# The last tile of a four-layer kernel: one norm earlier, one product ahead of another, and an end in two halves

## The chip, the cores and the metric

The kernel runs on one core of a Trainium2 chip. The metric is the device time of one execution in microseconds (us). One core has a matrix engine (TensorE, PE in the profile), a vector engine (VectorE, DVE), a scalar engine (ScalarE, ACT), a fourth engine for general work (GpSimd, POOL) and a queue that issues transfers (SyncE, SP). Each runs its own list of instructions in order and waits on semaphores for the others. Matrix products land in PSUM, in eight banks of 128x512 floats; GpSimd reads and writes SBUF only.

## The reference, cut to what matters

```python
x = L0_attn_x                                             # (2, 2048, 128)
x = _layernorm(x + linear_attention(x, Wq, Wk, Wv, Wo, bo))
x = _layernorm(x + int8_linear(x, weight_int8, weight_scale, bias))
x = _layernorm(x + gated_recurrence(x, W, b, ln_w, ln_b))
x = _layernorm(x + mixture_of_experts(x, Wg, W1, W2, W3, Ws1, Ws2, Ws3))

# mixture_of_experts, 8 experts of 176 units and a shared one of 352; w has two nonzero entries a token
h = silu(einsum('tc,ech->eth', xf, W1)) * einsum('tc,ech->eth', xf, W2)
y = einsum('eth,ehc,te->tc', h, W3, w)
y = y + (silu(xf @ Ws1) * (xf @ Ws2)) @ Ws3
```

The change lies in the last part, the mixture of experts and the layer norm behind it.

## The kernel before

The 4,096 tokens are handled in NT = 8 tiles of 512 tokens (four groups of 128, called 0 to 3 here). A first stage does the attention of all tiles. A second stage does the other three layers, with the layers of different tiles interleaved: while the mixture of experts of tile t runs (`moe_tile(t, p)`), the recurrence of tile t+2 and the preparation of tile t+1 are woven into it. In the last tile, t = 7, there is nothing left to weave in except the norm of tile 6. Everything is written out by hand: the order of each engine's list is the order of its code, and there is no scheduler.

The hidden units, 1,760 of them, are handled in NJ = 14 blocks of 128 (block number 2, the last of the shared expert's, has 96), numbered 0 to 13 here by the order in which they run. A product in full precision is done as three products of rounded halves (`product3`): high times high, weight high times data low, weight low times data high. For a block j of tile t the steps are, with the names that the later text uses:

- g(j), u(j): `up(t, p, j)` on TensorE, six products of 128x512 into two PSUM banks, out of `x3T_hi` and `x3T_lo`. u(j) waits until hid(j-2) is done, because that frees its bank.
- silu(j): `block_silu` on ScalarE, in place in the bank of g(j).
- gu(j), hid(j): `block_product` on VectorE, u(j) times the routing weight, then times silu(j).
- hi(j): `block_high` on ScalarE, the rounded high half of hid(j).
- lo(j): `block_low` on GpSimd, hid(j) minus hi(j), for every block but the very last one; lo(13) of the last tile is done by VectorE (`last_low`).
- down(j): `down(t, p, j)` on TensorE, three products that add into the bank `ps_y`. It waits for hi(j) and lo(j) together.

Loop step j of `moe_tile` issues up(j+3) (AHEAD = 3) and then down(j) on TensorE; silu(j+3) and hi(j+2) on ScalarE; gu, hid(j+3) on VectorE; lo(j+2) on GpSimd.

After block 13, `finish` copies `ps_y` to `yT` (ScalarE), turns it in four transposes (TensorE) and adds the residual into `y_moe` (VectorE). `finish_stats` takes statistics and mean and variance of each group of 128 tokens (VectorE). The inverse root is a power of -1/2 on GpSimd (`norm_std`), `shift` is minus the mean times it, and the normed rows are written to `x4`, which SP stores to `out` when all four groups are there. For tiles 0 to 6 this end is done inside the next tile: `finish` at step 2 or 3, the statistics after step 5, then all of the norm's small steps on GpSimd at step 8 (four instructions: variance plus epsilon, minus the mean, power, shift), and the four copies into `x4` on ScalarE, two at step 10 and two at step 11 (`finish_norm`). For tile 7 (`norm_at_once`), VectorE does the variance plus epsilon and the shift and writes groups 2 and 3; ScalarE writes groups 0 and 1.

## Time and profile before

| | us |
|---|---|
| median of 3 runs | 551.31 (550.76 to 551.58) |
| profiled execution | 550.73 |
| its span, first to last instruction | 548.9 |
| TensorE busy in the span | 491.2 |
| VectorE busy | 395.7 |
| ScalarE busy | 323.4 |
| GpSimd busy | 306.5 |

The profiled execution is one execution; its time is 1.8 us above its span (550.73 - 548.9), which lies outside the first and last instruction. The rows of the trace name each instruction by engine, line of the kernel and tiles, with buffer numbers left out, so `hid_lo` is any of its four buffers. A line such as L1471 is that of a helper: `product3` is L1471 to L1473, and the destination tells a down product (`bank<-hid_hi`) from an up product (`<-x3T_hi`).

### The profile page before, as it was taken

What the parts mean: (1) busy time and instruction counts of PE and PEld (TensorE: products, weight loads), DVE (VectorE), ACT (ScalarE), POOL (GpSimd) and SP (SyncE); (2) the same over time, 40 slices, a digit from 0 to 9 for tenths busy, and PEclk for the clock granted to TensorE, in tenths of its full rate; (3) what the DMA queues carried; (4) which work ended last, traced back from release to release, by engine and by line L of the source; (5) the groups of instructions that cost most, each with busy time, mean ns of one, the idle gap of its engine ahead of it and who ended that gap; (6) DMA issues with size and microseconds to landing.
All of it is one profiled execution on the core that took longest, in us unless ns stands there. A gap on an engine that the chain in (4) does not pass through costs nothing.

```text
span 548.9 us, 12742 instructions
## 1 busy us (share of the span) xinstructions
PE 491.2 (89%) x4267; PEld 394.2 (72%) x4267; DVE 395.7 (72%) x1102; ACT 323.4 (59%) x711; POOL 306.5 (56%) x416
## 2 busy tenths in 40 slices
PE   4899999999999675789999999999999999999992
PEld 3688888888888453666877777777777777777781
DVE  2276587687686767567877977887887887788673
ACT  3654665675672234357667667657657756756553
POOL 6844364364374122067577576676676667567562
PEclk9699999999999788789999999999999999999998
DMA  5610000000000000000000000000000000000001
GB/s 147 143 37 2 20 22 3 22 21 3 2 4 4 0 1 2 1 1 0 2 1 1 20 1 1 21 1 2 19 2 1 21 0 2 20 1 20 1 0 41
DMA packets 15063, 8.38 MB, mean 15 GB/s; under 512 B 1587, under 2 KB 14998, under 8 KB 14998
## 3 DMA queue, kind: packets, MB, share of 16 engines
q1 hardware_dynamic: 14998, 7.56, 5.2%
q8 instruction: 35, 0.57, 0.4%
q14 instruction: 30, 0.25, 0.1%
HBM read 5.46 MB, written 2.10 MB: 14 GB/s over the span
## 4 chain that ended last, share of the span: by engine, by line
PE 47%; DVE 19%; issue 14%; POOL 9%; ACT 9%; POOLq 1%; DVEq 0%; DMA 0%; SPq 0%; ACTq 0%
PE bank L1467 7%; PE bank0to L1540 5%; POOL hid_lo L959 4%; PE bank L1557 4%; PE bank0to L1471 4%; PE bank L1582 4%; PE bank L1471 4%; PE bank0to L1473 4%; PE bank0to L1472 4%; PE bank L1473 3%; PE bank L1472 3%; ACT x L579 3%; POOL rstd L918 3%; ACT hid_hi L682 2%; DVE cell L1268 2%
## 5 line engine op out<-in xcount | busy, mean ns | idle before, releaser
L959 POOL TENSOR_TENSOR hid_lo<-hid,hid_hi 128x512 fp32r<-128x512 f32 (+1 forms) x111 | 143.7, 1295 | 102.2 <-ACT hid_hi L682 99.2
L1390 DVE TENSOR_TENSOR gu<-bank0to,w_bc 128x512 f32<-128x512 f32 x88 | 60.6, 689 | 35.4 <-PE bank0to L1473 33.6
L1471 PE MATMUL bank0to<-x3T_hi,w_hi 128*128 128x512 f32 (+1 forms) x192 | 79.6, 415 | 1.6 <-DVE x3T_lo L1320 1.6
L1473 PE MATMUL bank0to<-x3T_hi,w_lo 128*128 128x512 f32 (+1 forms) x192 | 76.7, 400 | 0.0
L1472 PE MATMUL bank0to<-x3T_lo,w_hi 128*128 128x512 f32 (+1 forms) x192 | 76.6, 399 | 0.0
L682 ACT ACTIVATE hid_hi<-hid 128x512 fp32r<-128x512 f32 (+1 forms) x112 | 69.9, 624 | 6.4 <-DVE hid L1398 6.0
L1057 DVE TENSOR_TENSOR scores<-bank0to,causal_half 128x768 f32<-128x768 f32 x32 | 30.6, 956 | 41.8 <-PE bank0to L1540 41.5
L1394 DVE TENSOR_TENSOR hid<-gu,bank0to 128x512 f32<-128x512 f32 x64 | 44.0, 687 | 21.2 <-ACT bank0to L671 19.5
L671 ACT ACTIVATE bank0to<-bank0to 128x512 f32<-128x512 f32 x64 | 37.6, 588 | 31.3 <-PE bank0to L1473 31.2
L1471 PE MATMUL bank<-hid_hi,w_hi 128*128 128x512 f32 (+1 forms) x112 | 45.1, 402 | 1.8 <-POOL hid_lo L959 1.8
L1472 PE MATMUL bank<-hid_lo,w_hi 128*128 128x512 f32 (+1 forms) x112 | 44.3, 396 | 0.0
L1473 PE MATMUL bank<-hid_hi,w_lo 128*128 128x512 f32 (+1 forms) x112 | 44.1, 394 | 0.0
L1471 PEld LDWEIGHTS bank0to<-x3T_hi,w_hi 128*128 128x128 f32 (+1 forms) x192 | 36.4, 190 | 9.3 <-ACT x3T_hi L650 1.9
L1473 PEld LDWEIGHTS bank0to<-x3T_hi,w_lo 128*128 128x128 f32 (+1 forms) x192 | 36.4, 190 | 9.1
L509 ACT ACTIVATE v_own<-v_tok 32x128 f32<-32x128 f32 x128 | 40.5, 316 | 3.0
L1472 PEld LDWEIGHTS bank0to<-x3T_lo,w_hi 128*128 128x128 f32 (+1 forms) x192 | 36.5, 190 | 7.4
L1540 PE MATMUL bank0to<-qT,k_heads 32*128 32x64 f32 (+1 forms) x1024 | 35.8, 277 | 2.1 <-issue 2.1
L1540 PEld LDWEIGHTS bank0to<-qT,k_heads 32*128 32x128 f32 x1024 | 32.3, 190 | 6.9 <-issue 3.9
L918 POOL TENSOR_TENSOR rstd<-var_eps,minus_half 128x4 f32<-128x4 f32 x28 | 30.5, 1091 | 4.5 <-POOL minus L915 0.5
L1582 PE MATMUL bank<-scores,v_own 128*36 128x64 f32 (+1 forms) x1024 | 30.0, 213 | 0.0
L1582 PEld LDWEIGHTS bank<-scores,v_own 128*36 128x36 f32 x1024 | 26.5, 117 | 4.7 <-issue 0.3
L828 POOL TENSOR_SCALAR a_var<-a_mv 128x4 f32<-128x4 f32 x7 | 1.4, 195 | 47.1 <-DVE a_mv L1111 47.1
(229 smaller groups left out, 1177.6 us busy)
## 6 DMA issues: line engine op xcount, KB each, us to landing
x_cur<-in_L_attn_x_dram SPq DMA_DIRECT2D x8, 256.0 KB, 2.9
out_dram<-x SPq DMA_DIRECT2D x8, 256.0 KB, 2.3
w_ff<-in_L_ffn_W_dram SPq DMA_DIRECT2D x2, 704.0 KB, 5.8
w_ff<-in_L_ffn_W_dram SPq DMA_DIRECT2D x8, 88.0 KB, 5.0
w_ff<-in_L_ffn_Ws_dram SPq DMA_DIRECT2D x2, 176.0 KB, 6.3
w_nat<-in_L_attn_W_dram SPq DMA_DIRECT2D x1, 256.0 KB, 3.5
w_raw<-in_L_ffn_weight_int_dram SPq DMA_DIRECT2D x1, 128.0 KB, 3.7
w_ff<-in_L_ffn_Ws_dram SPq DMA_DIRECT2D x1, 128.0 KB, 4.9
```

Source lines behind the costliest of these rows:

```text
L509: nc.scalar.activation(v_own[p][32 * r:32 * r + 32, :, QUADS * b:QUADS * (b + 1), r, 0:D], v_tok[p][32 * b:32 * b + 32, :, r::4, 0:D], ACT ...
L682: nc.scalar.activation(hid_hi[b][0:m], hid[b][0:m], ACT.Copy).then_inc(s["hi_ready"], 1)
L918: nc.gpsimd.tensor_tensor(rstd[k][:], var_eps[k][:], minus_half[:], ALU.pow).then_inc(rs_r[k], 1)
L959: nc.gpsimd.tensor_tensor(hid_lo[b][0:m], hid[b][0:m], hid_hi[b][0:m].bitcast(F32), ALU.subtract)\
L1390: nc.vector.tensor_tensor(gu[j % 2][:], ps_u[j % 2][:], w_bc[p][:], ALU.mult)\
L1394: nc.vector.tensor_tensor(hid[b][:], gu[j % 2][:], ps_g[j % 3][:], ALU.mult)\
L1467: return nc.tensor.transpose(dst, src, ident[0:src.shape[0], 0:src.shape[0]])
L1471: nc.tensor.matmul(o, w1, x_hi, start=first, stop=False)
L1472: nc.tensor.matmul(o, w1, x_lo, start=False, stop=False)
L1473: return nc.tensor.matmul(o, w0, x_hi, start=False, stop=last)
L1540: ins = nc.tensor.matmul(ps_scores[:, g, at:at + span], k_heads[p][rows, 4 * n + b, :, :].rearrange("p r j -> p (r j)"), qT[p][rows, end - ...
L1582: ins = nc.tensor.matmul(ps_numT[rows, end - size:end], v_own[p][:, n, QUADS * b + g, :, :].rearrange("p r d -> p (r d)"), scores[:, g, at ...
```

## The change

In the last tile, and only there, four things change.

1. **The norm of tile 6.** VectorE now computes the variance plus epsilon right behind the statistics (after step 5); GpSimd does the power alone, at step 6 instead of 8; VectorE computes the shift and writes groups 2 and 3 after step 7 (`finish_half`); ScalarE writes groups 0 and 1 at step 8, ahead of silu(11) and hi(10), instead of all four groups at steps 10 and 11.
2. **The last up product.** g(13) and u(13) are issued directly behind g(12) and u(12), so ahead of down(9).
3. **Down products of blocks 10 to 13.** The two products that use the high half come first, and only the third one, with the low half, waits for lo.
4. **The end of tile 7 in halves.** The copy to `yT`, the transposes (into two banks), the residual sum, the statistics, the variance, the power and the shift are done for groups 0 and 1 and then for groups 2 and 3. ScalarE writes groups 0 and 1 to `x4`, VectorE groups 2 and 3, and each half has a store of its own.

```diff
         def norm_at_once(k, t):
-            return t == (NT - 1 if k == 3 else 0)
+            return t >= NT - 2 if k == 3 else t == 0
...
-            for t in range(0, NT):
+            for t in range(NT - 1):
                 store(t)
-            sp.wait_ge(s["out_stored"], 16 * NT)
+            sp.wait_ge(s["x4_ready"], SUB * (NT - 1) + 2)
+            sp.dma_start(out_tiles[NT - 1, :, 0:2, :], x4[:, 0:2, :]).then_inc(s["out_stored"], 16)
+            sp.wait_ge(s["out_shift"], 4)
+            sp.dma_start(out_tiles[NT - 1, :, 2:4, :], x4[:, 2:4, :]).then_inc(s["out_stored"], 16)
+            sp.wait_ge(s["out_stored"], 16 * (NT + 1))
...
+            def last_sums_out():
+                act.wait_ge(s["down_ps"], NJ * NT)
+                act.wait_ge(s["y_ps"], NT - 1)
+                for half in range(2):
+                    tok = slice(2 * P * half, 2 * P * (half + 1))
+                    nc.scalar.activation(yT[:, tok], ps_y[:, tok], ACT.Copy).then_inc(s["yT_ready"], 1)
...
-                    if j in (10, 11) and begun:
+                    if last and j == 8:
+                        finish_norm(t - 1, 0)
+                    elif j in (10, 11) and begun and not last:
                         finish_norm(t - 1, j - 10)
...
-                    if j == 8 and not (isinstance(t, int) and t == 0):
+                    if j == (6 if last else 8) and not (isinstance(t, int) and t == 0):
                         norm_std(3, t - 1, LN_EPS)
...
+            def finish_half(t):
+
+                dve.wait_ge(s["out_stored"], 16 * t)
+                norm(3, t, lambda n: x4[:, n, :], lambda n: y_moe[:, n, :], subs=(2, 3))
+
+            def last_half(p, half):
...
+                nc.vector.tensor_tensor(y_moe[:, part, :],
+                                        (ps_a, ps_b)[half][:].rearrange("p (s e) -> p s e", s=SUB)[:, part, :],
+                                        x3[p][:, part, :], ALU.add).then_inc(s["ymoe_ready"], 1)
...
+                    if last and j == 7:
+                        finish_half(t - 1)
...
-            finish(NT - 1, 1)
-            finish_stats(NT - 1)
+            last_half(1, 0)
+            last_half(1, 1)
+            out_shift(0)
+            out_shift(1)
+            last_normed()
...
+                if lo_ready:
+                    nc.tensor.matmul(o, w1, x_hi, start=first, stop=False)
+                    nc.tensor.matmul(o, w0, x_hi, start=False, stop=False)
+                    pe.wait_ge(s[lo_ready[0]], lo_ready[1])
+                    return nc.tensor.matmul(o, w1, x_lo, start=False, stop=last)
...
-                    if more:
+                    if more and not (last and nj == NJ - 1):
                         up(nt, np_, nj)
+                    if last and nj == NJ - 2:
+                        up(t, p, NJ - 1)
```

On TensorE, around the last up products, before: g(12) and u(12), down(9) (`hid_hi3`), then g(13). `bank0to3` holds the up products, `bank5` is `ps_y`.

```order
L1473 MATMUL bank0to3<-x3T_hi1,w_lo 128x512
L1471 MATMUL bank5<-hid_hi3,w_hi 128x512
L1472 MATMUL bank5<-hid_lo3,w_hi 128x512
L1473 MATMUL bank5<-hid_hi3,w_lo 128x512
L1471 MATMUL bank0to3<-x3T_hi1,w_hi 128x512
L1472 MATMUL bank0to3<-x3T_lo1,w_hi 128x512
```

The same place after, from the last product of u(12) on.

```order
L1546 MATMUL bank0to3<-x3T_hi1,w_lo 128x512
L1544 MATMUL bank0to3<-x3T_hi1,w_hi 128x512
L1545 MATMUL bank0to3<-x3T_lo1,w_hi 128x512
L1546 MATMUL bank0to3<-x3T_hi1,w_lo 128x512
L1544 MATMUL bank0to3<-x3T_hi1,w_hi 128x512
L1545 MATMUL bank0to3<-x3T_lo1,w_hi 128x512
L1546 MATMUL bank0to3<-x3T_hi1,w_lo 128x512
L1544 MATMUL bank5<-hid_hi3,w_hi 128x512
L1545 MATMUL bank5<-hid_lo3,w_hi 128x512
L1546 MATMUL bank5<-hid_hi3,w_lo 128x512
L1540 MATMUL bank5<-hid_hi0,w_hi 128x512
L1541 MATMUL bank5<-hid_hi0,w_lo 128x512
```

The three products of down(9) moved behind the six of g(13) and u(13); from down(10) on the product with the low half stands last of three.

On GpSimd, the low halves of the last tile before, from lo(8) (`hid_lo2`) to lo(12), and the power of tile 7.

```order
L959 TENSOR_TENSOR hid_lo2<-hid2,hid_hi2 128x512
L959 TENSOR_TENSOR hid_lo3<-hid3,hid_hi3 128x512
L959 TENSOR_TENSOR hid_lo0<-hid0,hid_hi0 128x512
L913 TENSOR_SCALAR var_eps3<-mv3 128x4
L915 TENSOR_SCALAR minus3<-mv3 128x4
L918 TENSOR_TENSOR rstd3<-var_eps3,minus_half 128x4
L921 TENSOR_TENSOR shift3<-minus3,rstd3 128x4
L959 TENSOR_TENSOR hid_lo1<-hid1,hid_hi1 128x512
L959 TENSOR_TENSOR hid_lo2<-hid2,hid_hi2 128x512
L908 TENSOR_TENSOR rstd3<-var_eps3,minus_half 128x4
```

The same after, again from lo(8).

```order
L981 TENSOR_TENSOR hid_lo2<-hid2,hid_hi2 128x512
L930 TENSOR_TENSOR rstd3<-var_eps3,minus_half 128x4
L981 TENSOR_TENSOR hid_lo3<-hid3,hid_hi3 128x512
L981 TENSOR_TENSOR hid_lo0<-hid0,hid_hi0 128x512
L981 TENSOR_TENSOR hid_lo1<-hid1,hid_hi1 128x512
L981 TENSOR_TENSOR hid_lo2<-hid2,hid_hi2 128x512
L1021 TENSOR_TENSOR rstd3<-var_eps3,minus_half 128x2 x2
```

The four small steps between lo(10) and lo(11) are gone, and one of them, the power, stands between lo(8) and lo(9).

On ScalarE, from hi(9) (`hid_hi3`) on, before.

```order
L682 ACTIVATE hid_hi3<-hid3 128x512
L671 ACTIVATE bank4<-bank4 128x512
L682 ACTIVATE hid_hi0<-hid0 128x512
L671 ACTIVATE bank0to3<-bank0to3 128x512
L682 ACTIVATE hid_hi1<-hid1 128x512
L579 ACTIVATE x4<-y_moe,shift3,rstd3 128x128 x2
L671 ACTIVATE bank0to3<-bank0to3 128x512
L682 ACTIVATE hid_hi2<-hid2 128x512
L579 ACTIVATE x4<-y_moe,shift3,rstd3 128x128 x2
L682 ACTIVATE hid_hi3<-hid3 128x512
L687 ACTIVATE yT<-bank5 128x512
```

The same after.

```order
L686 ACTIVATE hid_hi3<-hid3 128x512
L694 ACTIVATE x4<-y_moe,shift3,rstd3 128x128 x2
L675 ACTIVATE bank4<-bank4 128x512
L686 ACTIVATE hid_hi0<-hid0 128x512
L675 ACTIVATE bank0to3<-bank0to3 128x512
L686 ACTIVATE hid_hi1<-hid1 128x512
L675 ACTIVATE bank0to3<-bank0to3 128x512
L686 ACTIVATE hid_hi2<-hid2 128x512
L686 ACTIVATE hid_hi3<-hid3 128x512
L702 ACTIVATE yT<-bank5 128x256 x2
```

The copies into `x4` of tile 6 moved from ahead of silu(13) and hi(13) to ahead of silu(11), and two of the four went to VectorE.

## Rows read from the trace of the kernel before

**Rows 1.** The page, first line: the span.

```profile
span 548.9 us, 12742 instructions
```

**Rows 2.** Timeline, TensorE: start us, us, engine, line, operation, tiles [idle before, releaser].

```profile
532.74 0.39 PE L1471 MATMUL bank<-hid_hi,w_hi 128*128 128x512 f32 x1
...
533.44 0.39 PE L1471 MATMUL bank0to<-x3T_hi,w_hi 128*128 128x512 f32 x1
...
536.18 0.47 PE L1471 MATMUL bank<-hid_hi,w_hi 128*128 128x512 f32 x1 [0.48 <-POOL hid_lo L959]
...
538.39 0.47 PE L1471 MATMUL bank<-hid_hi,w_hi 128*128 128x512 f32 x1 [1.27 <-POOL hid_lo L959]
...
539.73 0.40 PE L1473 MATMUL bank<-hid_hi,w_lo 128*128 128x512 f32 x1
```

**Rows 3.** Timeline, ScalarE, 534 to 538 us.

```profile
534.89 0.88 ACT L579 ACTIVATE x<-y_moe,shift,rstd 128x128 f32<-128x128 f32 x2 [1.53 <-POOL shift L921]
...
535.68 0.58 ACT L671 ACTIVATE bank0to<-bank0to 128x512 f32<-128x512 f32 x1
...
537.48 0.61 ACT L682 ACTIVATE hid_hi<-hid 128x512 fp32r<-128x512 f32 x1
```

**Rows 4.** Timeline, GpSimd and VectorE, the last low halves.

```profile
533.42 1.03 POOL L918 TENSOR_TENSOR rstd<-var_eps,minus_half 128x4 f32<-128x4 f32 x1
...
534.75 1.29 POOL L959 TENSOR_TENSOR hid_lo<-hid,hid_hi 128x512 fp32r<-128x512 f32 x1
...
536.97 1.27 POOL L959 TENSOR_TENSOR hid_lo<-hid,hid_hi 128x512 fp32r<-128x512 f32 x1 [0.94 <-ACT hid_hi L682]
...
538.35 0.69 DVE L1408 TENSOR_TENSOR hid_lo<-hid,hid_hi 128x512 fp32r<-128x512 f32 x1 [1.30 <-POOL hid_lo L959]
```

**Rows 5.** Timeline, all engines, where tile 6's norm will stand.

```profile
529.34 1.29 POOL L959 TENSOR_TENSOR hid_lo<-hid,hid_hi 128x512 fp32r<-128x512 f32 x1 [0.80 <-ACT hid_hi L682]
529.48 0.69 DVE L1394 TENSOR_TENSOR hid<-gu,bank0to 128x512 f32<-128x512 f32 x1
...
530.15 0.58 ACT L671 ACTIVATE bank<-bank 128x512 f32<-128x512 f32 x1 [0.98 <-PE bank L1473]
...
530.85 0.69 DVE L1390 TENSOR_TENSOR gu<-bank0to,w_bc 128x512 f32<-128x512 f32 x1 [0.68 <-PE bank0to L1473]
```

**Rows 6.** Timeline, the end of tile 7.

```profile
540.16 0.60 ACT L687 ACTIVATE yT<-bank 128x512 f32<-128x512 f32 x1 [2.06 <-PE bank L1473]
...
540.81 0.66 PE L1467 MATMUL bank<-ident,yT 128*128 128x128 f32 x4 [0.69 <-ACT yT L687]
541.50 0.69 DVE L1414 TENSOR_TENSOR y_moe<-bank,x 128x512 f32<-128x512 f32 x1 [2.46 <-PE bank L1467]
...
543.72 1.01 POOL L908 TENSOR_TENSOR rstd<-var_eps,minus_half 128x4 f32<-128x4 f32 x1 [5.48 <-DVE var_eps L1221]
...
544.96 0.60 DVE L1229 TENSOR_SCALAR x<-y_moe,rstd,shift 128x128 f32<-128x128 f32 x2
545.01 0.88 ACT L696 ACTIVATE x<-y_moe,shift,rstd 128x128 f32<-128x128 f32 x2 [4.26 <-DVE shift L1225]
```

**Rows 7.** Groups by line and shape: engine, tiles, shapes, count | busy us, mean ns.

```profile
L522 ACT ACTIVATE numT<-bank 100x256 f32<-100x256 f32 x32 | 12.3, 383 | 24.6 <-PE bank L1557 24.0
```

**Rows 8.** Timeline, attention's last group of 128 tokens, the same chain once.

```profile
187.54 0.29 DVE L1100 TENSOR_TENSOR y_attn<-bank,x_bo 128x128 f32<-128x128 f32 x1 [0.30 <-PE bank L1601]
...
188.64 0.55 POOL L900 TENSOR_TENSOR last_rstd<-last_var,minus_half 128x1 f32<-128x1 f32 x1 [2.89 <-DVE last_var L1119]
```

**Rows 9.** Timeline, attention: VectorE and GpSimd in SBUF together.

```profile
115.75 1.27 POOL L810 TENSOR_TENSOR x_bo<-x_cur,rows_bc 128x512 f32<-128x512 f32 x1
115.80 1.50 DVE L1038 TENSOR_SCALAR exp_k<-exp_k 128x512 f32<-128x512 f32 x1
```

**Rows 10.** The page, part 6, transfers: tiles, queue, count, KB each, us to landing.

```profile
out_dram<-x SPq DMA_DIRECT2D x8, 256.0 KB, 2.3
...
gate_b<-in_L_attn_b_dram SPq DMA_DIRECT2D x4, 0.5 KB, 2.0
```

More of the change, by code:

```diff
@@ L687, in finish, with normed, last_normed @@
                 nc.scalar.activation(yT[:], ps_y[:], ACT.Copy).then_inc(s["yT_ready"], 1)
+            def normed(n):
+                nc.scalar.activation(x4[:, n, :], y_moe[:, n, :], ACT.Identity, bias=shift[3][:, n:n + 1],
+                                     scale=rstd[3][:, n:n + 1]).then_inc(nm_r[3], 1)
+            def last_sums_out():
[4 more added lines that the diff above has]
+                    nc.scalar.activation(yT[:, tok], ps_y[:, tok], ACT.Copy).then_inc(s["yT_ready"], 1)
+            def last_normed():
+                act.wait_ge(s["out_stored"], 16 * (NT - 1))
+                act.wait_ge(s["out_shift"], 1)
+                for n in (0, 1):
+                    normed(n)
             def finish_norm(t, half):
@@ L695, in finish_norm @@
                     for n in (0, 1):
-                        nc.scalar.activation(x4[:, n, :], y_moe[:, n, :], ACT.Identity, bias=shift[3][:, n:n + 1],
-                                             scale=rstd[3][:, n:n + 1]).then_inc(nm_r[3], 1)
+                        normed(n)
                     return
@@ L995, in _ @@
             moe_tile(NT - 1, 1, last=True)
-            norm_std(3, NT - 1, LN_EPS)
+            for half in range(2):
+                pool.wait_ge(ve_r[3], 2 * NT - 1 + half)
+                part = slice(2 * half, 2 * half + 2)
+                nc.gpsimd.tensor_tensor(rstd[3][:, part], var_eps[3][:, part], minus_half[:, part], ALU.pow)\
+                  .then_inc(s["out_rstd"], 1)
         @block.vector
@@ L1220, in norm_var @@
                 dve.wait_ge(nm_r[k], SUB * t)
[L1221 removed]
+                nc.vector.tensor_scalar(var_eps[k][:], mv[k][:, :, 1], eps, None, ALU.add)\
+                  .then_inc(ve_r[k], 2 if k == 3 else 1)
             def norm(k, t, dst, src, subs=range(SUB)):
@@ L1420, in finish_stats, with out_shift, last_normed @@
                 if norm_at_once(3, t):
-                    dve.wait_ge(s["out_stored"], 16 * t)
                     norm_var(3, t, LN_EPS)
-                    norm(3, t, lambda n: x4[:, n, :], lambda n: y_moe[:, n, :], subs=(2, 3))
+            def finish_half(t):
+                dve.wait_ge(s["out_stored"], 16 * t)
+                norm(3, t, lambda n: x4[:, n, :], lambda n: y_moe[:, n, :], subs=(2, 3))
+            def last_half(p, half):
+                subs = (2 * half, 2 * half + 1)
+                part = slice(2 * half, 2 * half + 2)
+                dve.wait_ge(s["y_ps"], NT + half)
+                dve.wait_ge(nm_r[3], SUB * (NT - 1))
+                nc.vector.tensor_tensor(y_moe[:, part, :],
+                                        (ps_a, ps_b)[half][:].rearrange("p (s e) -> p s e", s=SUB)[:, part, :],
+                                        x3[p][:, part, :], ALU.add).then_inc(s["ymoe_ready"], 1)
+                dve.wait_ge(s["ymoe_ready"], NT + half)
+                dve.wait_ge(mv_r[3], SUB * (NT - 1))
+                for n in subs:
+                    nc.vector.bn_stats(stats[3][:, n, :], y_moe[:, n, :]).then_inc(st_r[3], 1)
+                for n in subs:
+                    dve.wait_ge(st_r[3], SUB * (NT - 1) + n + 1)
+                    nc.vector.bn_aggr(mv[3][:, n, :], stats[3][:, n, :]).then_inc(mv_r[3], 1)
+                dve.wait_ge(mv_r[3], SUB * (NT - 1) + 2 * half + 2)
+                nc.vector.tensor_scalar(var_eps[3][:, part], mv[3][:, part, 1], LN_EPS, None, ALU.add).then_inc(ve_r[3], 1)
+            def out_shift(half):
+                part = slice(2 * half, 2 * half + 2)
+                dve.wait_ge(s["out_rstd"], half + 1)
+                nc.vector.scalar_tensor_tensor(shift[3][:, part], mv[3][:, part, 0], -1.0, rstd[3][:, part],
+                                               ALU.mult, ALU.mult).then_inc(s["out_shift"], 1)
+            def last_normed():
+                dve.wait_ge(s["out_stored"], 16 * (NT - 1))
+                dve.wait_ge(s["out_shift"], 2)
+                for n in (2, 3):
+                    nc.vector.tensor_scalar(x4[:, n, :], y_moe[:, n, :], rstd[3][:, n:n + 1], shift[3][:, n:n + 1],
+                                            ALU.mult, ALU.add).then_inc(s["out_shift"], 1)
             def moe_tile(t, p, k, last=False):
@@ L1467, in turn, with product3 @@
                 return nc.tensor.transpose(dst, src, ident[0:src.shape[0], 0:src.shape[0]])
-            def product3(o, w1, w0, x_hi, x_lo, first, last):
+            def product3(o, w1, w0, x_hi, x_lo, first, last, lo_ready=None):
+                if lo_ready:
[3 more added lines that the diff above has]
+                    return nc.tensor.matmul(o, w1, x_lo, start=False, stop=last)
                 nc.tensor.matmul(o, w1, x_hi, start=first, stop=False)
@@ L1790, in down @@
                 pe.wait_ge(s["hi_ready"], n + 1)
-                pe.wait_ge(s["lo_ready"], n + 1)
+                late = t == NT - 1 and j >= NJ - 4
+                if not late:
+                    pe.wait_ge(s["lo_ready"], n + 1)
                 product3(ps_y[:], *ff(2 * HALL + P * block_of(j), P, m), hid_hi[b][0:m], hid_lo[b][0:m],
-                         j == 0, j == NJ - 1)\
+                         j == 0, j == NJ - 1, ("lo_ready", n + 1) if late else None)\
                     .then_inc(s["down_ps"], 1)
@@ L1805, in finish, with last_turned @@
                 ins.then_inc(s["y_ps"], 1)
+            def last_turned():
+                pe.wait_ge(s["wT_ready"], NT)
+                for half in range(2):
+                    pe.wait_ge(s["yT_ready"], NT + half)
+                    pe.wait_ge(s["ymoe_ready"], NT - 1)
+                    for n in (2 * half, 2 * half + 1):
+                        ins = turn((ps_a, ps_b)[half][:, P * n:P * n + P], yT[:, P * n:P * n + P])
+                    ins.then_inc(s["y_ps"], 1)
             def moe_tile(t, p, last=False):
```

12 lines of the change are left out of this document (5 added, 7 removed).

## The prediction, made before the changed kernel ran

> **What bounds the kernel now.** The page was read first, for the span of 548.9 us [rows 1]; then the chain of waits of the last 20 us, which shows where the engines stop keeping pace; then the timeline of each engine from 525 us on, since the change touches nothing earlier. Until 535.3 us TensorE is the bound: its products start 0.23 us apart (down(9) at 532.74, three products later g(13) at 533.44) and the others wait for it [rows 2]. From there it waits: 0.48 us ahead of down(11), 1.27 us ahead of down(12), both for a low half by GpSimd, and again ahead of down(13); its last product starts at 539.73 [rows 2]. The reader is to see why GpSimd is late: between lo(10) and lo(11), which starts at 534.75, it does the small steps of tile 6's norm, with a power of 1.03 us among them [rows 4]. ScalarE, in order, then waits 1.53 us for that norm's shift, and only behind its two copies comes silu(13) at 535.68, though g(13) was complete around 534.3 [rows 3]. So hid(13), hi(13) at 537.48 and lo(12) at 536.97 are all late. Behind the last product everything is one serial chain without cover: copy 540.16, turns 540.81, sum 541.50, statistics, power 543.72, copies to `x4` 545.01 to 545.89 [rows 6], and a store of 2.3 us [rows 10].
>
> **Part 1, the norm of tile 6.** It leaves GpSimd four small steps less between lo(10) and lo(11), and adds a power between lo(8) and lo(9). lo(8) ended at about 528.54 (lo(9) starts at 529.34 after 0.80 us idle [rows 5]); the power of 1.0 us ends at about 529.65, so lo(9) runs 529.7 to 531.0, 0.4 us late. Nobody needs it before down(9), which starts at 534.1 in the new order: free. On VectorE the variance step (some 0.2 us) pushes gu(9) into slack that it has each block (0.68 us idle ahead of gu(11) [rows 5]): free. The shift and two copies come behind hid(10), which ends at 530.17 [rows 5]; from the power's end to the ScalarE copies it took 545.01 - 544.73 = 0.28 us for the shift with its handovers [rows 6], so ScalarE's copies start at 530.45. Queued behind them on ScalarE are silu(11) and hi(10): the pair occupies it 0.79 us (534.89 to 535.68 [rows 3]), so silu(11) starts at 531.24 instead of 530.15 [rows 5], hi(10) runs 531.7 to 532.4, and lo(10) 532.5 to 533.8. On VectorE the pair of copies takes 0.60 us alone [rows 6], but lo(9) is running beside it until 531.0. An operation of the same kind that began beside a GpSimd sum took 1.50 us and ended at 117.30, 0.28 us after that sum's end at 117.02 [rows 9]. So I take the first copy to end at 531.3 and the second at 531.5, gu(11) to start at 531.5 instead of 530.85, and hid(11) to end at 532.9. Its waiter is u(13) at 533.44: half a microsecond of cover is left, and each 0.1 us beyond it would be paid in full.
>
> The Trainium skill ("SBUF — State Buffer", section "SBUF: two separate sides") has it that whichever of GpSimd and such a VectorE operation starts first holds the shared port for its whole instruction while the other blocks. By that rule VectorE copies placed beside the low halves speak against the change: the norm's copies would stand behind lo(9) for 0.6 us. By the row the sum is the same, since the stretch is under the cover; with plain 0.60 us copies it would also be the same.
>
> **Part 2, the last up product earlier.** g(13) starts at 532.74 instead of 533.44, u(13) at 533.44; down(9) follows at 534.14. The six products cost nothing, they only change places. A consumer starts 0.43 us after the last product of its input starts (539.73 to 540.16 [rows 2, 6]): silu(13) at 533.6 instead of 535.68, gu(13) at 534.35, hid(13) done after two steps of 0.69 us at 535.8, hi(13) 535.9 to 536.5 instead of 537.48 to 538.09 [rows 3]. Without this part, gu(13) would start at 535.03 as before and all of this would be 0.65 us later.
>
> **Part 3, the low half last.** GpSimd, with nothing between, does lo(10), lo(11), lo(12) at 1.3 us each [rows 4]: 533.8, 535.1, 536.5. VectorE's lo(13) waits for lo(12) and hi(13), both at 536.5, and takes 0.69 us: 536.6 to 537.3. TensorE without any wait would start its 21st product from 532.74 at 532.74 + 20 x 0.233 = 537.4; lo(13) ends at 537.3 and its product can start some 0.15 us later, 537.5. Before, 539.73 [rows 2]. **Gain 2.2 us**; at most 2.33 (TensorE's own work), and at least 1.2 if hi(10), lo and hid come a microsecond later than laid out. The order of the three products is worth the last two, 0.47 us of this: in the old order both would follow lo(13).
>
> **Part 4, the end in halves.** Copy to sum took 541.50 - 540.16 = 1.34 us [rows 6]. A copy of half the columns took 0.38 us [rows 7] against 0.60; two turns take between 0.33 (half of the 0.66 for four [rows 6]) and 0.66, I take 0.38, since they overlap; with handovers of 0.05 and 0.03: 0.84. **Gain 0.5** (0.2 to 0.6). From sum to power it took 543.72 - 541.50 = 2.22 us for four groups [rows 6], 188.64 - 187.54 = 1.10 us for one [rows 8]; by a line between them 1.47 us for two. VectorE does it twice, the second behind the first: the second power starts 1.43 + 1.47 = 2.90 us after the first sum. **Loss 0.7** (0.3 to 0.9). A power of two columns: 0.55 for one [rows 8], 1.01 for four [rows 6], so 0.70: **gain 0.3**. The first power runs beside the second half's statistics. Then shift and VectorE's copies, 0.60 us, instead of ScalarE's, which ended 0.33 us later [rows 6]: **gain 0.3**. Part 4 without the store: 0.5 - 0.7 + 0.3 + 0.3 = 0.4 us. The first half's store goes out about 0.4 us before the second is ready; its issue hides there. The last store is 128 KB instead of 256: 2.3 us for 256 KB, 2.0 for 0.5 KB [rows 10], so 2.15 or a little less: **gain 0.2** (0 to 0.45).
>
> The Trainium skill ("DMA: Bandwidth & Descriptors", section "Rules for kernel authors") advises coalescing many small transfers into one large one, since small ones pay mostly overhead. By it the split would give nothing back and the sum would be 0.2 us less; a fixed part near 2.0 us agrees with the 0.5 KB row.
>
> **Sum.** 2.2 + 0.4 + 0.2 = 2.8 to 2.9 us; I take 2.9 with the rounding above (2.23, 0.46, 0.2). Span 548.9 - 2.9 = 546.0, the profiled execution 550.73 - 2.9 = 547.8. That execution lies 0.6 us under the median of 551.31, so the median comes to 548.4.
>
> **The rivals.** (a) *The two chains through GpSimd and hid(13) are late.* hi(13) and lo(12) come out within 0.1 us of each other, so a delay in either passes to the end. For: four engines hand on to one another in the new places, and ScalarE has 1.1 us less slack before hi(10). Against: each step is a row. With a loss of 0.6 to 1.7 us of the 2.9: about 549.5. (b) *VectorE's copies wait twice for GpSimd*, by the rule on the port above: the second copy is caught by a low half as well, 1.3 us more, hid(11) ends at 534.2, u(13) and all behind it 0.8 to 1.3 us late: 549.5. Against: lo(10) cannot start before 532.4. (c) *The halves give the gain back.* If the two stores follow one another, the second landing up to 2.3 us behind the first instead of overlapping, the end gains 0.4 and loses 1.9: 2.9 - 1.9 = 1.0, 550.3, within 0.2% of before. Against: 256 KB cost only 0.3 us more than 0.5 KB [rows 10], so most of a transfer's time does not look like work that two of them would queue for. (d) *Slower.* u(13) now stands ahead of down(9), so TensorE's wait for hid(11) holds down(9), (10) and all that follow, whose inputs are ready. The place is the in-order wait at 533.44; every microsecond that hid(11) comes later is paid in full, as TensorE has no other idle time left. The 2.9 us are eaten when it ends at 533.44 + 2.9 = 536.3, and the kernel is slower by over 0.2% from 537.5 on, at 552.5 us. ScalarE's copies wait for the power through VectorE's shift; were that power held behind lo(9) and lo(10) (two times 1.3 us beyond its place), with the copies stretched, this could come about. By the list order the power stands ahead of both, which speaks against it.
>
> **How the numbers follow.** A measurement of this kernel can tell about 0.2%, 1.1 us, from no change. Forecast as laid out, gain 2.2 to 3.6: 0.70. (a) 0.13, (b) 0.05, (c) 0.08, (d) 0.04. So faster by over 0.2%: 0.70 + 0.13 + 0.05 = 0.88; within: 0.08; slower: 0.04. The range takes the forecast's bounds (2.33 + 0.6 + 0.45 on the good side and a loss of 0.3 instead of 0.7, gain about 3.7, 547.6) and (a) and (b) down to a gain of 1.4, 549.9; (c) and (d) are left out.
>
> **What would show it.** Right: no idle time of TensorE ahead of down(11) and down(12); the last product at 537.5; silu(13) at 533.6; lo(10) at 532.5, lo(12) ending near 536.5; yT's first half at about 537.9, the second power 3.7 us behind it; last copy ending at 543.2; the second store landing in 2.1 us. Wrong: idle time of TensorE ahead of u(13) with hid(11) as releaser (d, b); lo(12) ending after 537 (a); VectorE's two copies of tile 6 together over 1.5 us (b); the store of the second half landing after more than 2.3 us (c).

## The result, and the profile after

The changed kernel ran at a median of 546.03 us (544.83 to 547.60, six runs), the kernel before beside it at 551.03 us (549.94 to 552.01, six runs): ratio 0.9923, 95% interval 0.9902 to 0.9944, which is 3.1 to 5.4 us faster. The direction was as forecast; the time lies below the range of 547.6 to 549.9.

The two profiled executions give another picture of the same change: 550.73 us with a span of 548.9 before, 547.60 us with a span of 545.7 after, 3.1 to 3.2 us apart. The prediction had 547.8 and 546.0 for these two numbers. So there are two questions: where the 3.2 us of the trace come from, and why the medians stand 5.0 us apart.

The page of the changed kernel, its first line, the granted clock of TensorE in 40 slices, and the two kinds of stores (count, KB each, us to landing):

```profile
span 545.7 us, 12737 instructions
...
PEclk9699999999999889689999999999999999999998
...
out_dram<-x SPq DMA_DIRECT2D x7, 256.0 KB, 2.3
...
out_dram<-x SPq DMA_DIRECT2D x2, 128.0 KB, 1.8
```

The timeline of the changed kernel in its last tile, all engines; the columns are those of [rows 2]:

```profile
528.47 1.02 POOL L930 TENSOR_TENSOR rstd<-var_eps,minus_half 128x4 f32<-128x4 f32 x1
...
529.45 0.69 DVE L1421 TENSOR_TENSOR hid<-gu,bank0to 128x512 f32<-128x512 f32 x1
...
529.56 1.28 POOL L981 TENSOR_TENSOR hid_lo<-hid,hid_hi 128x512 fp32r<-128x512 f32 x1
...
530.06 0.81 DVE L1252 SCALAR_TENSOR_TENSOR shift<-mv,rstd 128x4 f32<-128x4 f32 x1
...
530.90 0.60 DVE L1256 TENSOR_SCALAR x<-y_moe,rstd,shift 128x128 f32<-128x128 f32 x2
530.96 0.88 ACT L694 ACTIVATE x<-y_moe,shift,rstd 128x128 f32<-128x128 f32 x2 [1.57 <-DVE shift L1252]
...
531.75 0.58 ACT L675 ACTIVATE bank<-bank 128x512 f32<-128x512 f32 x1
...
533.04 3.80 POOL L981 TENSOR_TENSOR hid_lo<-hid,hid_hi 128x512 fp32r<-128x512 f32 x3 [2.20 <-ACT hid_hi L686]
...
533.81 0.58 ACT L675 ACTIVATE bank0to<-bank0to 128x512 f32<-128x512 f32 x1
...
536.90 0.50 PE L1543 MATMUL bank<-hid_lo,w_hi 128*128 128x512 f32 x1
536.95 0.69 DVE L1435 TENSOR_TENSOR hid_lo<-hid,hid_hi 128x512 fp32r<-128x512 f32 x1 [1.19 <-POOL hid_lo L981]
...
537.70 0.50 PE L1543 MATMUL bank<-hid_lo,w_hi 128*128 128x512 f32 x1
```

The reader is to see that the waits of [rows 2 to 4] are gone. silu(13) starts at 533.81 (535.68 before), lo(10) to lo(12) run without a gap from 533.04 to 536.84 (lo(12) ended at 538.24 before), and TensorE waits only ahead of the low product of down(12), at 536.90, and of the last product, at 537.70 instead of 539.73. One thing is new: the shift of tile 6 takes 0.81 us.

The end of tile 7, same view:

```profile
538.24 0.66 ACT L702 ACTIVATE yT<-bank 128x256 f32<-128x256 f32 x2 [1.81 <-PE bank L1543]
538.72 0.67 PE L1535 MATMUL bank<-ident,yT 128*128 128x128 f32 x4 [0.52 <-issue]
539.16 0.42 DVE L1461 TENSOR_TENSOR y_moe<-bank,x 128x256 f32<-128x256 f32 x1 [1.52 <-PE bank L1535]
...
540.61 0.69 POOL L1021 TENSOR_TENSOR rstd<-var_eps,minus_half 128x2 f32<-128x2 f32 x1 [3.77 <-DVE var_eps L1472]
...
541.88 0.69 POOL L1021 TENSOR_TENSOR rstd<-var_eps,minus_half 128x2 f32<-128x2 f32 x1 [0.58 <-DVE var_eps L1472]
541.96 0.88 ACT L694 ACTIVATE x<-y_moe,shift,rstd 128x128 f32<-128x128 f32 x2 [3.07 <-DVE shift L1477]
...
542.87 0.37 SPq L441 DMA_DIRECT2D out_dram<-x  x1
542.88 0.60 DVE L1485 TENSOR_SCALAR x<-y_moe,rstd,shift 128x128 f32<-128x128 f32 x2
543.51 0.37 SPq L443 DMA_DIRECT2D out_dram<-x  x1
```

From the copy to the issue of the last store it is 543.51 - 538.24 = 5.27 us, against 5.80 before (540.16 to 545.96). From that issue to the end of the span it is 2.19 us, against 2.94.

### The profile page after: what moved, and what is told of

It is laid out like the page before. It is cut to its first block and busy times, and to the rows that moved or that the text cites. A ratio compares the mean times of both kernels' runs of the same rounds, so it can differ in the third digit from the quotient of the medians.

```text
span 545.7 us, 12737 instructions
## 1 busy us (share of the span) xinstructions
PE 491.1 (90%) x4267; PEld 394.2 (72%) x4267; DVE 397.8 (73%) x1109; ACT 322.8 (59%) x710; POOL 306.2 (56%) x414
## 5 line engine op out<-in xcount | busy, mean ns | idle before, releaser
L1544 PE MATMUL bank<-hid_hi,w_hi 128*128 128x512 f32 (+1 forms) x108 | 43.2, 400 | 0.0
L1545 PE MATMUL bank<-hid_lo,w_hi 128*128 128x512 f32 (+1 forms) x108 | 42.7, 396 | 0.0
L1546 PE MATMUL bank<-hid_hi,w_lo 128*128 128x512 f32 (+1 forms) x108 | 42.6, 395 | 0.0
```

What stands on the lines that cost most here:

```text
L1544: nc.tensor.matmul(o, w1, x_hi, start=first, stop=False)
L1545: nc.tensor.matmul(o, w1, x_lo, start=False, stop=False)
L1546: return nc.tensor.matmul(o, w0, x_hi, start=False, stop=last)
```

## The experiments

Since the time up to 250 us differs from one execution to the next, tails are counted from one point that all traces share: the start of the statistics of tile 6 in the last tile (525.90 us in the kernel before, 525.87 in the changed one, called after from here on). The numbers of this table are in us behind that point, differences of rows of each run's timeline; the last column takes the span from each run's page. E1 is the changed kernel a second time, so its row shows how closely a tail repeats: 0.01 us up to the last issue, 0.05 us at the end of the span. E5 to E10 and E12 are one execution each, so only their tails are read and not their times.

```
kernel                         lo(12) ends  last product  copy to yT  last store issued  end of span
before                            12.34        13.83        14.26          20.06            23.00
after                             10.97        11.83        12.37          17.64            19.83
E1 the changed kernel again       10.98        11.83        12.36          17.64            19.88
E2 end whole, parts 1 to 3        10.97        11.82        12.36          18.28            20.97
E3 end in halves alone            12.35        13.83        14.27          19.55            22.15
E4 one store                      10.97        11.82        12.36          17.68            20.41
E5 part 1 undone                  12.34        13.21        13.73          19.02            21.64
E6 part 2 undone                  11.01        11.99        12.53          17.80            20.02
E7 part 3 undone                  10.97        12.45        12.88          18.16            20.37
E8 lo(9) behind the shift         10.88        11.74        12.27          17.55            19.74
E9 lo(9) behind the copies        10.59        11.50        11.98          17.26            19.49
E10 three stores                  10.97        11.84        12.37          17.91            19.91
E11 E9 and E10 together           10.60        11.51        11.98          17.51            19.55
E12 tile 6's store late           10.97        11.82        12.36          17.64            19.80
```

**E1, the changed kernel once more.** No edit.

> The changed kernel once more, unaltered, timed beside the kernel before. Theory A: the change is worth the 3.1 to 3.2 us that the two profiled executions show (span 548.9 to 545.7, both at a mean granted clock of 0.964 to 0.965), and the rest of the 5.0 us between the medians is the granted clock of TensorE, which differs from one execution to the next (0.964 to 0.981 in the six of the changed kernel, whose spans go from 545.7 to 542.9) and lies before the last tile. Then the medians stand 3.1 us apart, within 1 us, ratio about 0.994, and the kernel before also shows executions about 2.7 us under its median when its clock is 0.98. Theory B: the changed kernel itself draws the higher clock more often. Then the medians stand 4 to 5 us apart again, and the kernel before never has a clock above 0.97.

Measured: 546.80 us (544.53 to 548.28, six runs) against 550.45 us for the kernel before (547.10 to 552.42, 27 runs), ratio 0.9933, interval 0.9906 to 0.9959. The medians stand 3.65 us apart. The kernel before shows mean granted clocks from 0.962 to 0.981 too. Over all its executions whose clock is listed, 40 of them, 20 lie under 0.97 with a median span of 548.8 us and 20 above with 546.65; of the 12 of the changed kernel 7 lie under it with 545.1 and 5 above with 543.0. So the higher clock comes about as often with either kernel (theory B falls), and the two groups of the same kernel lie 2.1 us of span apart. In each group the kernels stand 3.7 us apart in the medians of the spans. Taken value by value (0.964, 0.967, 0.974, 0.977, 0.981), where some values have a single execution of the changed kernel, it is 3.1 to 3.6 us. Theory A holds in kind: its 3.1 to 3.2 us lie inside the interval of this run, 2.3 to 5.2 us, and the tails of the table show where they are; up to half a microsecond beyond them stays unplaced.

Where the clock differs can be read in the stretches of three traces: busy time of each engine, then granted clock, share of the transfers, GB/s. First the kernel before:

```profile
10.00:30.00 20.00, 15.97 (x171) 13.21 (x172) 7.06 (x20) 11.27 (x29) 17.08 (x32) 0.74 0.65 157
30.00:180.00 150.00, 144.19 (x2550) 126.81 (x2545) 108.78 (x333) 88.84 (x244) 69.67 (x114) 1.00 0.04 12
180.00:250.00 70.00, 52.05 (x249) 37.85 (x250) 47.84 (x157) 26.33 (x49) 21.72 (x26) 0.83 0.00 1
250.00:540.00 290.00, 274.02 (x1287) 212.10 (x1285) 227.97 (x579) 192.28 (x383) 191.45 (x222) 1.00 0.02 7
```

The changed kernel's, in which the first and third stretch read the same, 0.74 and 0.83:

```profile
10.00:30.00 20.00, 15.97 (x173) 13.18 (x173) 7.08 (x20) 11.29 (x29) 17.09 (x32) 0.74 0.69 158
...
180.00:250.00 70.00, 52.08 (x249) 37.78 (x250) 47.84 (x157) 26.33 (x49) 21.76 (x27) 0.83 0.00 1
```

And E3's, an execution at 0.982:

```profile
10.00:30.00 20.00, 17.23 (x182) 13.69 (x181) 7.76 (x21) 12.18 (x31) 16.13 (x31) 1.00 0.63 157
...
180.00:250.00 70.00, 50.92 (x254) 37.94 (x254) 49.60 (x164) 28.61 (x55) 23.62 (x29) 0.88 0.00 1
```

All of the difference in clock lies ahead of 250 us. From there on the clock is 1.00, its 2.4 GHz level, in all three, and the shared point comes at 525.90 us in the kernel before and 523.35 in E3, 2.55 us apart with the same work up to it. Most of that does not come from the first stretch, where the clocks differ most: the last power of attention starts at 188.64 and 187.92, 0.7 us apart, the first low half by GpSimd at 230.19 and 228.96, 1.2 apart, and the seventh at 250.17 and 247.54, 2.6 apart. Nor does the mean clock alone set the time. In the kernel before, the eight executions at 0.977 have a median span of 547.8 us and the six at 0.974 one of 546.3, and E7 reached the shared point at 521.93 with 0.980, E3 at 523.35 with 0.982.

**E2, the end whole.** Part 4 undone, parts 1 to 3 kept; the lists of ScalarE, GpSimd, TensorE and SyncE go back in the same way. On VectorE:

```diff
...
-            last_half(1, 0)
-            last_half(1, 1)
-            out_shift(0)
-            out_shift(1)
-            last_normed()
+            finish(NT - 1, 1)
+            finish_stats(NT - 1)
+            finish_half(NT - 1)
...
```

> The changed kernel with part 4 undone: copy, turn, sum, statistics, norm and store of the last tile whole, as before; parts 1 to 3 stay. By the profile of after: the last product at 537.7 stays; from copy to last write 5.7 us as before instead of 5.25, so 0.5 us lost; the 256 KB store costs 0.75 us more to the end of the span (2.94 against 2.19). Sum: 1.2 us slower than the changed kernel, span about 546.9. By the prediction's own terms (halves 0.4, store 0.2) it would be 0.6 us, span 546.3.

Measured: 547.02 us, ratio 0.9949 (0.9925 to 0.9973); span 544.3 at a clock of 0.980, so it has to be counted from the shared point: 20.97 against 19.83, 1.14 us, as laid out from the trace of after, and twice what the prediction's terms say. 0.65 us of it lies between the copy and the last issue (the whole end took 5.92 us here and 5.80 in the kernel before), 0.50 behind it.

**E3, the end in halves alone.** Parts 1, 2 and 3 undone (E5, E6 and E7 show these edits one by one).

> The kernel before with part 4 alone: parts 1, 2 and 3 undone, the end in halves kept. If the parts are independent, the last product starts at 539.7 as before and the span is 548.9 - 1.2 = 547.7. The rival is that the end in halves is worth only 0.6 us (span 548.3).

Measured: 547.90 us, ratio 0.9963 (0.9944 to 0.9982); 22.15 us behind the shared point, so 0.85 us shorter than before, between the two expectations. The last product is at 13.83 exactly as before. The halves save 0.51 us up to the last issue, nearly the 0.53 of the pair of profiles, but only 0.34 behind it: here the 128 KB stores landed after 2.2 and 2.3 us, not 1.8 (E12 comes back to this).

**E4, one store for the last tile.**

```diff
             sp.wait_ge(s["x4_ready"], SUB * (NT - 1) + 2)
-            sp.dma_start(out_tiles[NT - 1, :, 0:2, :], x4[:, 0:2, :]).then_inc(s["out_stored"], 16)
             sp.wait_ge(s["out_shift"], 4)
-            sp.dma_start(out_tiles[NT - 1, :, 2:4, :], x4[:, 2:4, :]).then_inc(s["out_stored"], 16)
+            sp.dma_start(out_tiles[NT - 1], x4[:]).then_inc(s["out_stored"], 16)
...
```

> The changed kernel with one store of 256 KB for the last tile, issued when all four groups are in x4, instead of two of 128 KB. Theory of size: a store of 128 KB lands in 1.8 us against 2.3, so one store costs 0.5 us at landing and up to 0.75 to the end of the span: 546.2 to 546.4. The prediction's term: 0.2 us, 545.9. Rival: nothing of the gain at the end is the store's size, and the end of the span stays 2.19 us behind the store's issue: 545.7.

Measured: 546.19 us, ratio 0.9927 (0.9905 to 0.9950), which alone tells nothing apart. From the shared point 20.41 against 19.83: the split of the store is worth 0.58 us (0.53 against E1's 19.88). The stretches behind the issue show how it comes about (after the first numbers, busy times of the engines; the last three numbers are granted clock, share of the transfers, GB/s). In E4:

```profile
542.20:543.20 1.00, 0.00 (x0) 0.00 (x0) 0.00 (x0) 0.00 (x0) 0.00 (x0) 0.50 0.84 260
```

The one store moved its 256 KB at 260 GB/s in this microsecond; in the changed kernel the two halves move one behind the other:

```profile
543.70:544.30 0.60, 0.00 (x0) 0.00 (x0) 0.00 (x0) 0.00 (x0) 0.00 (x0) 0.50 0.72 218
544.50:545.10 0.60, 0.00 (x0) 0.00 (x0) 0.00 (x0) 0.00 (x0) 0.00 (x0) 0.50 0.62 189
```

The first half is through before the second begins, so the last bytes are out half a transfer earlier behind the last issue. The theory of size stands; the prediction's 0.2 us does not.

**E5, part 1 undone.**

```diff
-            return t >= NT - 2 if k == 3 else t == 0
+            return t == (NT - 1 if k == 3 else 0)
...
-                    if last and j == 8:
-                        finish_norm(t - 1, 0)
-                    elif j in (10, 11) and begun and not last:
+                    if j in (10, 11) and begun:
...
-                    if j == (6 if last else 8) and not (isinstance(t, int) and t == 0):
+                    if j == 8 and not (isinstance(t, int) and t == 0):
...
-                    if last and j == 7:
-                        finish_half(t - 1)
```

> The changed kernel with part 1 undone: tile 6's norm on GpSimd at step 8 and on ScalarE at steps 10 and 11, as before. Times are counted from the start of the statistics of tile 6 (525.90 in before, 525.87 in after), since the granted clock of the first 250 us differs from run to run. Last product: 13.8 us behind that point before, 11.8 after. Theory: GpSimd's four small steps delay lo(11), ScalarE waits for the shift until 8.9, hi(12) and lo(12) are late, lo(12) ends at 12.3 and the last product starts at 13.2, so this part is worth 1.3 to 1.4 of the 2.0 us. Rival: the early up product and the order of the three products carry the gain, and without part 1 it starts at 12.3 or earlier.

Measured: the last product at 13.21, as the theory has it. Part 1 is worth 13.73 - 12.37 = 1.36 us at the copy. lo(12) ends at 12.34, the same as before, so the early up product bought nothing for it.

**E6, part 2 undone.**

```diff
-                    if more and not (last and nj == NJ - 1):
+                    if more:
                         up(nt, np_, nj)
-                    if last and nj == NJ - 2:
-                        up(t, p, NJ - 1)
```

> The changed kernel with part 2 undone: g(13) and u(13) behind down(9), as before. The prediction's step: everything behind u(13) 0.65 us later. With the trace of after: hid(13) 0.6 us later, hi(13) ends at 11.3 instead of 10.6 behind the statistics' start, but lo(12) ended only at 11.0 anyway, so the last product starts 0.3 us later (12.1). Rival: 0.65 us (12.5).

Measured: the last product at 11.99, 0.16 us later than in after: less than either expectation. hi(13) starts 0.65 us later (10.58 against 9.93), exactly the prediction's step, but 0.5 of it had been slack, since lo(12) ends at 10.97 in after and at 11.01 here.

**E7, part 3 undone.**

```diff
-                late = t == NT - 1 and j >= NJ - 4
+                late = False
```

> The changed kernel with part 3 undone: the product with the low half second of three, all three behind the wait for both halves. Theory: one product more stands behind lo(13), and one restart, so ScalarE's copy comes 0.5 us later (12.9 behind the statistics' start instead of 12.4). Rival: nothing, if lo(12) and not lo(13) sets the end.

Measured: the copy at 12.88, 0.51 us later. The order of the three products is worth what was laid out. The three parts undone one by one come to 1.36 + 0.16 + 0.51 = 2.03 us, all together they gave 14.26 - 12.37 = 1.89.

**E8, lo(9) held for the shift.** In `block_low`:

```diff
                 pool.wait_ge(s["hi_ready"], n + 1)
+                if n == NJ * (NT - 1) + 9:
+                    pool.wait_ge(rs_r[3], 2 * (NT - 1))
```

> The changed kernel with one wait more: GpSimd's lo(9) waits until VectorE has computed tile 6's shift. In after that shift, a VectorE operation with two inputs in SBUF, took 0.81 us beside lo(9) instead of the 0.16 of the last tile. Theory (the two engines exclude each other in SBUF): the shift takes 0.16 us, ScalarE's copies start 0.6 us earlier, lo(10) starts at 6.5 behind the statistics' start instead of 7.2, hi(13) and lo(12) end together near 10.5, and the last product starts at 11.45 instead of 11.8: 0.35 us faster. Rival (the shift waits for something else, such as the power's result to land): it stays at 0.8 us and holding lo(9) back makes lo(9) to lo(12) later or leaves them where they are: same or up to 0.4 us slower.

Measured: the shift takes 0.16 us instead of 0.81 and ScalarE's copies start at 4.44 instead of 5.09, but the last product gains only 0.09 us (11.74). lo(9) now starts at 4.48, and VectorE's two copies, ready at the same moment, meet it instead of the shift: hid(11) starts at 6.74, against 6.56 in after. The collision had moved, not gone; the size of the gain was wrong for that reason:

```profile
529.34 1.73 DVE L1258 TENSOR_SCALAR x<-y_moe,rstd,shift 128x128 f32<-128x128 f32 x2
```

The two copies took 1.73 us instead of 0.60.

**E9, lo(9) held for the copies.** The same place, another wait:

```diff
+                if n == NJ * (NT - 1) + 9:
+                    pool.wait_ge(nm_r[3], SUB * (NT - 1))
```

> The changed kernel with GpSimd's lo(9) held until all four copies of tile 6 into x4 are done. Times from the start of the statistics of tile 6. Theory: with nothing of GpSimd beside them, VectorE's shift takes 0.16 us and its two copies 0.60 (4.4 to 5.0), gu(11) starts near 5.0 instead of 5.55, hid(11) ends at 6.6 instead of 7.25; lo(9) runs 5.45 to 6.75, lo(10) from 6.8, lo(12) ends at 10.65, and the last product starts at 11.5 to 11.6 (11.83 in after, 11.74 with lo(9) held for the shift alone): 0.2 to 0.3 us faster than after. Rival: holding lo(9) back by 1.8 us makes GpSimd's queue the bound and lo(12) ends at 11 or later as in after: no gain.

Measured: the last product at 11.50, the end of the span at 19.49, 0.34 us under the changed kernel. The timeline of E9 on VectorE:

```profile
527.79 0.15 DVE L1254 SCALAR_TENSOR_TENSOR shift<-mv,rstd 128x4 f32<-128x4 f32 x1
527.98 0.60 DVE L1258 TENSOR_SCALAR x<-y_moe,rstd,shift 128x128 f32<-128x128 f32 x2
```

Nothing of it is stretched any more, and the last products start 0.23 us apart, up to 11.50, which is 535.11 in this trace:

```profile
535.11 0.44 PE L1545 MATMUL bank<-hid_lo,w_hi 128*128 128x512 f32 x1
```

TensorE runs without a wait to its last product, and the gain there is 13.83 - 11.50 = 2.33 us, the most that the prediction allowed for (TensorE's own work).

**E10, three stores.**

```diff
-            sp.wait_ge(s["out_shift"], 4)
-            sp.dma_start(out_tiles[NT - 1, :, 2:4, :], x4[:, 2:4, :]).then_inc(s["out_stored"], 16)
+            for n in (2, 3):
+                sp.wait_ge(s["out_shift"], n + 1)
+                sp.dma_start(out_tiles[NT - 1, :, n:n + 1, :], x4[:, n:n + 1, :]).then_inc(s["out_stored"], 16)
...
```

> The changed kernel with groups 2 and 3 of the last tile stored apart, 64 KB each, as soon as each is written. Theory of transport: the data of a 128 KB store moved for 0.45 us, of a 256 KB store for 0.9 us, and all else behind the issue is fixed; the last 64 KB are issued 0.1 us later than the 128 KB of after (SP's issue takes 0.37 us, the groups come 0.26 us apart) and move for 0.22 us: span 0.1 us shorter, 19.7 behind the statistics' start. Rival, a fixed price for each further store: 0.3 to 0.4 us longer.

Measured: 19.91, 0.08 us longer than after and 0.03 longer than E1, so neither: no change that can be told from a repeat. The 64 KB stores land in 1.6 us, 0.2 less than 128 KB, as the transport has it, but the issue of each took 0.43 to 0.46 us and not 0.37, and the last one left 0.27 us later than in after:

```profile
L444 SPq DMA_DIRECT2D out_dram<-x x2: 431/445/459, 540.7 to 541.2; - x2
DMA to landing us min/median/max: 1.6/1.6/1.7
```

**E11, both.**

> Both edits together, timed: lo(9) held until tile 6's copies are done, and groups 2 and 3 stored apart. If both gain as laid out, 0.3 + 0.1 = 0.4 us under the changed kernel at the same granted clock (19.4 us from tile 6's statistics to the end of the span, 19.83 in after), 3.6 us under the kernel before. In the medians that is a ratio near 0.9930, give or take the 0.002 to 0.003 that the granted clock of the first 250 us makes.

Measured: 545.59 us (543.66 to 547.43) against 550.00 us, ratio 0.9911, interval 0.9883 to 0.9939; 19.55 behind the shared point, so 0.28 us under the changed kernel; the 0.06 over E9 is no more than a repeat differs by. It has the lowest median of the versions that were timed more than once, but the medians cannot tell it from the changed kernel, whose interval overlaps.

**E12, tile 6's store held back.**

```diff
             for t in range(NT - 1):
+                if t == NT - 2:
+                    sp.wait_ge(s["hi_ready"], NJ * NT)
                 store(t)
```

> The changed kernel with tile 6's store held until hi(13) is done, so that it is issued 10.6 us behind the start of tile 6's statistics instead of 6.0, as late as in the runs with part 1 undone (11.75). In those two runs the last 128 KB store landed 2.2 to 2.3 us behind its issue and the span ended 2.6 us behind it; in five runs with part 1 in place it was 1.8 and 2.2. Theory: the last stores land later because tile 6's store runs shortly before them; then it is 2.3 and 2.6 here too, and the span is 0.4 us longer, 20.2. Rival: something else of part 1's place (such as a fetch of instructions that falls before or behind the stores) makes it; then it stays at 1.8 and 19.8.

Measured: the store of tile 6 issued at 10.63, the last stores still land in 1.8 us, the span ends at 19.80. The theory falls. The traces point to the rival. Beside the stores' own queue a transfer view lists packets of the instruction queue, 8 KB each, and in E3 and E5 one of them started among the data of the last stores (543.51 us in E3, where the data moved from 543.14 to 544.65). The view of E3 from 542.9 to 545.5 us:

```profile
q1 hardware_dynamic: 544, 0.26, 34.3%
q14 instruction: 1, 0.01, 1.3%
```

The same view of the changed kernel, 543.5 to 545.7 us, has the stores alone:

```profile
q1 hardware_dynamic: 544, 0.26, 39.4%
```

In both E3 and E5 some 20 GB/s went on for another 0.4 us behind the bulk of the data. The kernel before has such a packet too, at 546.72 us, 0.15 us ahead of its last store's data, and the same trickle behind its data, for 0.2 us, up to 548.08. In the eleven other traces (the changed kernel, E1, E2, E4, E6 to E12) no such packet falls among the last store's data, and there is no such end. The two go together in all fourteen traces, but no run moved the packet by itself, so it is not shown to be the cause.

## Why the prediction was right or wrong

**What bounds the kernel, and the direction**: right. The idle times read in [rows 2 to 4] were the gain, E5 shows that the norm of tile 6 made most of it, 1.36 of the 1.89 us at the copy.

**The median and the range**: wrong, and this is the step that put the time outside. The prediction says "That execution lies 0.6 us under the median of 551.31, so the median comes to 548.4", and its range holds only bounds of the terms; the differences between executions of one kernel are put at nothing. Its base was three executions, 0.8 us apart. E1 shows executions of the kernel before from 547.1 to 552.4 us. The clocks of the three are not on record, but two of them, 551.31 and 551.58, lie above every listed execution of that kernel at 0.97 or more (the highest took 550.91); three of the six of the changed kernel came at 0.973 to 0.981. The error of the sum itself, 0.3 us, would have left the time inside the range: 548.4 - 0.3 = 548.1. Of the 5.0 us between the medians 3.2 are the tail's. The other 1.8 are not in the last tile; that they come mostly from which executions were drawn fits E1, where the same kernel came to 546.80, 3.65 us under the kernel before, but it is not shown, since the clocks of the six executions of the kernel before are not on record.

**Part 1, free and under cover**: the sum was nearly right, the mechanism was off by one instruction. The prediction let VectorE's copies be stretched by lo(9) and put the ScalarE copies at 530.45, behind a shift of ordinary length. In the trace the shift itself was held: 0.81 us, ending at 530.87, 0.03 us after lo(9) ended (529.56 + 1.28 = 530.84). So ScalarE's copies came 0.5 us later than laid out, silu(11) at 531.75 and not 531.24, lo(10) at 533.04 and not 532.5, lo(12) ended at 536.84 and not 536.5. E8 and E9 show the cause by taking it away. VectorE's copies, started when lo(9) was over, took their 0.60 us; beside lo(9), in E8, they took 1.73, so the stretch that the prediction laid out for them is real where the two meet. The Trainium skill ("SBUF — State Buffer", section "SBUF: two separate sides") counts a VectorE operation with two inputs in SBUF among those that exclude a GpSimd operation that reads SBUF; the shift reads `mv` and `rstd` there, and the 0.81 us agree. The rule was weighed for the copies only.

**Part 2**: the step was right (silu(13) predicted at 533.6, measured 533.81; 0.65 us of hi(13), E6), but what it is worth was overrated: 0.16 us, since lo(12), not hi(13), was last.

**Part 3, gain 2.2 us at the last product**: measured 2.03 (539.73 to 537.70); with the restart of a product that waited, 0.50 us long instead of 0.40, the copy follows after 0.54 instead of 0.43 us, and 1.92 is left. This is rival (a) in small: lo(12) was 0.3 us late, and 0.2 of it came out at the last product, since the handover from lo(13) was 0.1 us shorter than laid out. TensorE also waited 0.2 us ahead of the low product of down(12), where no wait was laid out.

**Part 4 without the store, gain 0.4**: measured 5.80 - 5.27 = 0.53 us. The terms held one by one: copy to sum 0.92 (0.84 laid out), first sum to second power 2.72 (2.90), power 0.69 (0.70), second power to last copy 1.60 (0.70 + 0.83 = 1.53).

**The store, gain 0.2**: wrong by a factor: 2.94 - 2.19 = 0.75 us in the pair of profiles, 0.58 against the same kernel with one store (E4). The price had come from a 0.5 KB load [rows 10], which bounds the fixed part of another kind of transfer. A store's bytes moved for 0.9 us of its 2.3, and half of that, with some change, is what the half saves: from the last issue to the end of the span it is 2.69 and 2.73 us with 256 KB (E2, E4) and 2.19 with 128. The rest of the 0.75 is that the kernel before took 2.94 for the same 256 KB, in the trace that has an instruction packet beside its last store (see E12). Three stores gained nothing (E10), since the queue's issue then sets the pace. The prediction weighed the rule on coalescing of the Trainium skill ("DMA: Bandwidth & Descriptors", section "Rules for kernel authors"), by which small transfers pay mostly overhead; the rule puts that under 64 KB. The halves are 128 KB, and E4 decides: the split gave 0.58 us, as the first half moves while the second is being made.

**Sum**: 1.92 + 0.53 + 0.75 = 3.2 us in the traces where 2.9 was predicted. Rivals (b), (c) and (d) did not happen: hid(11) ended at 533.12, 0.3 us ahead of u(13), so of the half microsecond of cover 0.2 was used up.

## What to carry to other kernels

When several engines hand a chain on at the end of a kernel, small steps of other work placed ahead of its links can cost in full; moving one norm two steps earlier, with three of its four small steps off GpSimd, was worth 1.36 us, and the reordering of the products 0.16 and 0.51. No run tells the earlier place from the change of engine. Ask of every VectorE operation that is moved beside GpSimd work, however small, whether it reads two SBUF inputs or copies within SBUF, since both kinds were held here until the GpSimd instruction had ended (0.81 us for 0.16, 1.73 for 0.60), and look for a place where GpSimd can wait instead. Before a range is given, look how far executions of one kernel lie apart, and at which granted clocks; and price the last store by how long its bytes move.

## What the runs showed of the hardware

- A VectorE operation on 128x4 with both inputs in SBUF took 0.81 us beside a GpSimd subtraction of 1.28 us and 0.15 to 0.16 us without it (E8, E9). Holding GpSimd back for 1.8 us made the whole faster by 0.34 us.
- The granted clock between 10 and 30 us was 0.74 in some executions and 1.00 in others of the same code, with 0.83 or 0.88 between 180 and 250 us. Half of the 40 executions of the kernel before have a mean clock under 0.97, and they are 2.1 us of span longer than the other half; of the 2.55 us between two traces only 0.7 came before 188 us. The mean clock does not order the executions: those at 0.977 were longer than those at 0.974.
- Data of a 256 KB store moved for 0.9 us, beginning 0.9 us behind the issue; 256, 128 and 64 KB landed after 2.3, 1.8 and 1.6 us. In two runs 128 KB took 2.2 to 2.3 us, and in both an 8 KB packet of the instruction queue started among the data; that it is the cause is not shown.
